# Two mixture-of-experts layers: stationary gate/up weights in the routed stage, another way to fill the slot table, row loads up front, shared-expert units between row turns

## The edit

- Slot table: GpSimd copies the default entry into the SBUF tile `slot_info`, and SyncE writes that tile to DRAM in one DMA; the zero rows are written by SyncE too. ScalarE issues no DMA any more.
- Row stage: all 16 row loads are issued at the start, each with a semaphore of its own; four buffers `xnb` of normalised rows instead of two; the writes of normalised rows are issued after all loads. ScalarE makes one copy of the turned rows instead of two, and the router's matmuls read it.
- Six shared units (and the down halves that belong to them) stand between the row turns, not four; the routing steps are placed by unit; `hidden` has two buffers.
- Routed stage: ScalarE copies the gate and up weights of the tile's expert into a fixed place (`staged`, in rows of `x_all` that are done with). TensorE takes 128 x 128 blocks of these as stationary and moves the turned rows (128 columns), so that the product comes out turned; `hs`, the four transposes and ScalarE's copy of them are gone. Gate and up have two pairs of PSUM banks.

```diff
+ROUTE_AT = {"logits": 6, "steps": (6, 7, None, 10, 11, 12, 13, 14), "prefix": 10, "ex": 9}
+UNIT_AT = {"pe": {4 + 2 * k: k for k in range(6)}, "act": {5 + 2 * k: k for k in range(6)}, "dve": {6 + 2 * k: k for k in range(5)}}
 # sync
+            for g in range(4, GROUPS):
+                load_group(g)
...
+            sp.wait_ge(s_filled, 1)
+            sp.dma_start(slots_p, slot_info[:, :, :]).then_inc(s_fill, 16)
...
+            for g in range(GROUPS):
+                keep_group(g)
 # scalar
-            act.dma_start(slots_p,
-                          const[:, C_FILL:C_FILL + ENTRY].unsqueeze(1).broadcast_to([P, SLOT_TILES, ENTRY])).then_inc(s_fill, 16)
-            act.dma_start(dst_t[TT], const[:, C_ZERO:C_ZERO + D]).then_inc(s_spare, 16)
-            act.dma_start(normed_t[TT], const[:, C_ZERO:C_ZERO + D]).then_inc(s_zeros, 16)
-                nc.scalar.activation(sg[:, :], pG[:, :], ACT.Silu).then_inc(Q["sg"], 1)
-                act.wait_ge(Q["ht"], i + 1)
-                nc.scalar.activation(hT[:, :], pH[:, :], ACT.Copy).then_inc(Q["hT"], 1)
+            def stage(i, q, half):
+                if half == 0:
+                    wait(act, R["u"], i - 1)
+                e = act.value_load(tile_expert[0:1, bass.ds(i, 1)], min_val=0, max_val=E - 1)
+                nc.scalar.activation(staged[:, q, half * UP:(half + 1) * UP], Wf[:, bass.ds(e * EXPERT + half * UP, UP)],
+                                     ACT.Copy).then_inc(R["staged"], 1)
+            def routed(i, q):
+                more = not isinstance(i, int) or i + 1 < SLOT_TILES
+                if more:
+                    stage(i + 1, 1 - q, 0)
+                act.wait_ge(R["g"], i + 1)
+                wait(act, R["h"], i)
+                nc.scalar.activation(sg[:, :], gate_up(q)[0][:, :], ACT.Silu).then_inc(R["sg"], 1)
+                if more:
+                    stage(i + 1, 1 - q, 1)
 # tensor, routed stage
-                for bank, at, s in ((pG, 0, "g"), (pU, UP, "u")):
-                    for c in range(DC):
-                        last = nc.tensor.matmul(bank[:, :], xT[:, c * P:(c + 1) * P], expert(e, at + c * H, H),
-                                                start=(c == 0), stop=(c == DC - 1))
-                    last.then_inc(Q[s], 1)
+            def up(i, q):
+                pe.wait_ge(R["staged"], 2 * (i + 1))
+                pe.wait_ge(R["xT"], i + 1)
+                wait(pe, R["h"], i - 1)
+                for bank, at, s in zip(gate_up(q), (0, UP), ("g", "u")):
+                    for b in range(HC):
+                        for c in range(DC):
+                            last = nc.tensor.matmul(bank[:, b * P:(b + 1) * P], staged[:, q, at + c * H + b * P:at + c * H + (b + 1) * P],
+                                                    xT[:, c * P:(c + 1) * P], start=(c == 0), stop=(c == DC - 1))
+                    last.then_inc(R[s], 1)
-                for k in range(HC):
-                    last = nc.tensor.transpose(pH[:, k * P:(k + 1) * P], hs[:, k * P:(k + 1) * P], ident)
-                last.then_inc(Q["ht"], 1)
 # vector, routed stage
-                nc.vector.tensor_tensor(hs[:, :], sg[:, :], pU[:, :], ALU.mult).then_inc(Q["h"], 1)
+                nc.vector.tensor_tensor(hT[:, q, :], sg[:, :], gate_up(q)[1][:, :], ALU.mult).then_inc(R["h"], 1)
```

More of the change, by code:

```diff
@@ L165, in moe @@
         xT = sb("xT", [P, DC * P])
-        hidden = sb("hidden", [P, HC, SG * P])
+        hidden = [sb("hidden", [P, HC, SG * P]), spare]
         ys2 = sb("ys2", [P, 2, 2, D])
         sg = sb("sg", [P, H])
-        hs = sb("hs", [P, H])
-        hT = sb("hT", [P, HC * P])
+        hT = sb("hT", [P, 2, HC * P])
         ys = sb("ys", [P, 2, D])
@@ L183, in moe @@
         s_bias = sem("bias")
-        s_w = [sem(f"w{e}") for e in range(E + 1)]
+        s_wu = sem("wu")
+        s_wd = sem("wd")
+        s_w = [sem(f"w{e}") for e in range(E)]
+        s_filled = sem("filled")
         s_fill = sem("fill")
         s_spare = sem("spare")
-        s_xin = [sem(f"xin{q}") for q in range(2)]
+        s_xin = [sem(f"xin{g}") for g in range(GROUPS)]
         s_nhalf = sem("nhalf")
@@ L194, in moe @@
         s_tr = sem("tr")
-        s_xTr = sem("xTr")
         s_xTa = sem("xTa")
@@ L198, in moe @@
         s_L = sem("L")
-        s_kept = [sem(f"kept{q}") for q in range(2)]
+        s_kept = [sem(f"kept{q}") for q in range(NB)]
         s_zeros = sem("zeros")
@@ L240, in over_tiles @@
             pairs = (n - 1 - head) // 2
-            with eng.Fori(head // 2, head // 2 + pairs) as j:
-                step(j * 2, 0)
-                step(j * 2 + 1, 1)
+            first = head // 2
+            for a, b in ((first, PAUSE // 2), (PAUSE // 2, first + pairs)) if pause else ((first, first + pairs),):
+                if pause and a > first:
+                    pause()
+                with eng.Fori(a, b) as j:
+                    step(j * 2, 0)
+                    step(j * 2 + 1, 1)
             for i in range(head + 2 * pairs, n):
@@ L251, in _, with load_group, load_expert, keep_group @@
         def _(sp):
+            def load_group(g):
+                sp.dma_start(x_all[:, g * RG:(g + 1) * RG, :], src_g[g]).then_inc(s_xin[g], 16)
+            def load_expert(e):
+                sp.dma_start(W[:, e, :], weights["moe"][e]).then_inc(s_w[e], 16)
+            def keep_group(g):
+                sp.wait_ge(s_norm, RG * (g + 1))
+                sp.dma_start(normed_g[g], xnb[:, g % NB, :, :]).then_inc(s_kept[g % NB], 16)
+            def store(i):
+                sp.wait_ge(S["ys"], i + 1)
+                sp.dma_start(dst_g[i], ys2[:, i % 2, :, :]).then_inc(S["store"][i % 2], 16)
@@ L261, in keep_group @@
[L261 to L286, removed]
@@ L308, in _ @@
             pool.memset(nhalf[:, :], -0.5).then_inc(s_nhalf, 1)
+            pool.wait_ge(s_const, 16)
+            nc.gpsimd.tensor_copy(slot_info[:, :, :],
+                                  const[:, C_FILL:C_FILL + ENTRY].unsqueeze(1).broadcast_to([P, SLOT_TILES, ENTRY])).then_inc(s_filled, 1)
+            for k in range(K):
+                nc.gpsimd.tensor_copy(entries[:, k, :, ID:ID + 1], const[:, C_TOKEN:C_TOKEN + TT].unsqueeze(2)).then_inc(s_entry, 1)
             pool.wait_ge(s_nhalf, 1)
@@ L349, in _ @@
             pool.wait_ge(s_zeros, 16)
-            for q in range(2):
-                pool.wait_ge(s_kept[q], 8 * GROUPS)
+            for q in range(NB):
+                pool.wait_ge(s_kept[q], 16 * (GROUPS // NB))
             for i in range(SLOT_TILES + LAG):
@@ L404, in shared, with silu @@
[L404 to L408, removed]
+            def silu(k):
+                act.wait_ge(S["g"], k + 1)
+                wait(act, S["h"], k)
+                nc.scalar.activation(sg[:, :], gate_up(k)[0][:, :], ACT.Silu).then_inc(S["sg"], 1)
+            for g in range(GROUPS):
+                act.wait_ge(s_tr, g + 1)
+                nc.scalar.activation(turned[:, g // 2, :, g % 2 * RG * P:(g % 2 + 1) * RG * P],
+                                     (pX, pC)[g % 2][:, :].rearrange("p (c n) -> p c n", c=DC), ACT.Copy).then_inc(s_xTa, 1)
+                if g in UNIT_AT["act"]:
+                    silu(UNIT_AT["act"][g])
@@ L409, in shared @@
+            for k in range(len(UNIT_AT["act"]), SHARED_UNITS):
+                silu(k)
+                if k == ROUTE_AT["ex"]:
                     act.wait_ge(s_diff, 1)
                     nc.scalar.activation(ex[:, :], r1[:, :], ACT.Exp).then_inc(s_ex, 1)
[L411 to L415, removed]
+            def stage(i, q, half):
[4 more added lines that the diff above has]
+                                     ACT.Copy).then_inc(R["staged"], 1)
@@ new lines, in routed @@
+            def routed(i, q):
[7 more added lines that the diff above has]
+                    stage(i + 1, 1 - q, 1)
+            act.wait_ge(s_map, 1)
+            for e in range(E - 1):
+                act.wait_ge(s_w[e], 16)
@@ L417, in _ @@
+            act.wait_ge(S["ys"], 2 * STAGED_GROUPS)
+            stage(0, 0, 0)
+            stage(0, 0, 1)
+            over_tiles(act, SLOT_TILES, routed, pause=lambda: act.wait_ge(s_w[E - 1], 16))
         @block.tensor
@@ L427, in logits, with shared_up @@
                                                 router[:, c, :], start=(c == 0), stop=(c == DC - 1))
                 last.then_inc(s_lg, 1)
-            def shared_up(g, b):
-                wait(pe, S["h"], g * HC + b - 1)
-                for bank, at, s in zip(gate_up(b), (0, UP), ("g", "u")):
+            def shared_up(k):
+                g, b = k // HC, k % HC
+                if k == 0:
+                    pe.wait_ge(s_wu, 16)
+                pe.wait_ge(s_xTa, 2 * (g + 1))
+                wait(pe, S["h"], k - 1)
+                for bank, at, s in zip(gate_up(k), (0, UP), ("g", "u")):
@@ L434, in shared_up, with shared_down @@
                     for c in range(DC):
                         at_c = at + c * H + b * P
```

(231 more changed lines are left out.)

111 lines of the change are left out of this document (38 added, 73 removed).

## The program it belongs to

```python
def moe(x):                                   # x is already layer-normed
    shared = (silu(x @ sw1) * (x @ sw3)) @ sw2
    logits = x @ router_w.T + experts_bias
    rw, sel = top_k(logits, 2)
    rw = softmax(rw)
    out = sum(rw[k] * ((silu(x @ w1[sel[k]]) * (x @ w3[sel[k]])) @ w2[sel[k]]) for k in (0, 1))
    return out + shared
x = x + 0.5 * moe(layernorm(x))
x = x + mamba(layernorm(x))                   # not touched by the change
x = x + 0.5 * moe(layernorm(x))
```

## The kernel as it stood

| what | value |
|---|---|
| time, median of 3 runs | 2642.31 us (2639.78 to 2648.07) |
| the profiled execution, its own time | 2639.98 us |
| its span | 2638.2 us |
| TensorE matmul (PE) busy | 2214.9 us, 84% |
| VectorE (DVE) busy | 1511.2 us, 57% |
| GpSimd (POOL) busy | 1334.9 us, 51% |
| ScalarE (ACT) busy | 938.1 us, 36% |
| mean granted TensorE clock | 0.921 of full speed |
| row and shared stages of a, up to the first turn of routed rows | 0 to 248 us |
| routed stage of a | 248 to 668 us |
| second MoE (c) | about 1970 to 2638 us |

### Profiler output for the unedited kernel

The page is one execution under the profiler, slowest core; times in us unless marked ns, Lnnn a source line. Parts: engine busy times, 40 slices in busy tenths (PEclk is TensorE's granted clock), DMA queues, the critical chain, the costliest instruction groups (busy, mean ns, idle before and its releaser), DMA issues. The chain is left out here.

```text
span 2638.2 us, 31926 instructions
## 1 busy us (share of the span) xinstructions
PE 2214.9 (84%) x8476; PEld 1358.1 (51%) x8477; DVE 1511.2 (57%) x2256; ACT 938.1 (36%) x1775; POOL 1334.9 (51%) x1098
## 2 busy tenths in 40 slices
PE   7698999999557686877878786876768899999998
PEld 5355666666233444544454544444536465666665
DVE  5211222222189999999999999999724312222222
ACT  3110221112255464655656464655332111111121
POOL 1071444444157777686867677686301352444443
PEclk8899999999779698999979898997988899999999
DMA  6923222222211111111111111011029622222222
GB/s 159 92 97 125 44 44 44 45 45 43 59 38 34 36 41 45 37 33 48 34 49 33 41 41 45 29 48 33 29 69 123 124 73 67 44 46 44 45 44 34
DMA packets 113434, 145.22 MB, mean 55 GB/s; under 512 B 32800, under 2 KB 88800, under 8 KB 110880
## 3 DMA queue, kind: packets, MB, share of 16 engines
q1 hardware_dynamic: 62880, 105.61, 12.9%
q0 software_dynamic: 31360, 37.38, 8.8%
q10 hardware_dynamic: 19072, 0.82, 3.4%
HBM read 103.12 MB, written 40.65 MB: 54 GB/s over the span
## 5 line engine op out<-in xcount | busy, mean ns | idle before, releaser
L1063 POOL TENSOR_TENSOR b_dB<-b_dtz,b_Bn 128x512 f32<-128x512 f32 x512 | 673.0, 1320 | 319.4 <-DVE b_h L1455 257.8
L1455 DVE TENSOR_TENSOR_SCAN b_h<-b_dA,b_state,b_dB 128x512 f32<-128x512 f32 x512 | 651.5, 1273 | 10.7 <-ACT b_dA L1192 5.2
L1225 PE MATMUL b_pH<-const,b_h 128*128 128x128 f32 x2048 | 356.3, 305 | 272.4 <-DVE b_acc L1470 217.3
L1192 ACT ACTIVATE b_dA<-b_dt,b_negA 128x512 f32<-128x512 f32 x512 | 352.1, 689 | 428.7 <-DVE b_h L1455 424.4
L1225 PEld LDWEIGHTS b_pH<-const,b_h 128*128 128x128 f32 x2048 | 258.7, 155 | 456.1 <-issue 201.5
L1470 DVE SCALAR_TENSOR_TENSOR b_acc<-b_pH,b_C,b_acc 128x512 f32<-128x512 f32 x480 | 351.1, 732 | 20.5 <-PE b_pH L1225 20.2
L343 POOL DMA_INDIRECT x<-a_ys,a_slot_ids x71 | 112.4, 1584 | 154.9 <-DVE a_ys L736 140.3
L343 POOL DMA_INDIRECT out<-c_ys,c_slot_ids x71 | 112.4, 1582 | 155.0 <-DVE c_ys L736 140.5
L707 DVE TENSOR_TENSOR c_hs<-c_sg,c_pU 128x512 f32<-128x512 f32 x71 | 48.8, 687 | 240.5 <-PE c_pU L484 240.5
L707 DVE TENSOR_TENSOR a_hs<-a_sg,a_pU 128x512 f32<-128x512 f32 x71 | 48.8, 687 | 239.2 <-PE a_pU L484 239.2
L484 PE MATMUL a_pG<-Wa,a_xT 128*128 x284 | 138.9, 612 | 0.8 <-DVE a_xT L701 0.6
(11 more groups left out here) (267 smaller groups left out, 3585.4 us busy)
## 6 DMA issues: line engine op xcount, KB each, us to landing
b_Bn<-b_rows SPq DMA_DIRECT2D x128, 256.0 KB, 3.3
Wa<-moe SPq DMA_DIRECT2D x9, 1536.0 KB, 7.4
Wc<-moe SPq DMA_DIRECT2D x9, 1536.0 KB, 7.5
a_x_all<-x SPq DMA_DIRECT2D x16, 256.0 KB, 2.9
normed_a<-a_xnb SPq DMA_DIRECT2D x16, 256.0 KB, 2.4
x<-a_ys SPq DMA_DIRECT2D x16, 256.0 KB, 2.3
b_xf<-x SPq DMA_DIRECT2D x8, 512.0 KB, 3.9
b_xb<-x SPq DMA_DIRECT2D x8, 512.0 KB, 4.0
```

The lines of the kernel that those rows point to most:

```text
L1063: g.tensor_tensor(dB[:, u % B_BUFS, :], dtz[:, q, k, :], Bn[:, n % 2, :], ALU.mult).then_inc(s_dB, 1)
L1192: a.activation(dA[u % A_BANKS][:, :], dt[:, q, k, :], ACT.Exp, scale=negA[:, k * N + n:k * N + n + 1]).then_inc(s_dA, 1)
L1225: last = t_.transpose(bank[:, i * P:(i + 1) * P], part, ident)
L1455: v_.tensor_tensor_scan(h[:, n % H_BUFS, k, :], dA[u % A_BANKS][:, :], dB[:, u % B_BUFS, :], initial=state[:, n, k:k + 1], op0=ALU.mult, o ...
```

## Forecast, written ahead of the run

Both MoE parts were taken as bound by TensorE. Shared-stage stalls 38 us, earlier routed start 12 us and routed stage 64 us summed to 114 us saved, so about 2527 us, range 2490 to 2570 us.

## On the chip

New time over old: 0.9533, so faster.

The changed kernel takes 2520.94 us (median of 4 runs, 2518.06 to 2524.56); the kernel before took 2645.19 us (2639.78 to 2648.62) beside it. The ratio is 0.9533, with a 95% interval of 0.951 to 0.9556: 124 us less. The profiled execution spans 2516.3 us.

The account below looks back on a forecast made before the run.

Parts of the forecast that it names:

- ScalarE's queue behind the fill: Shared stage, both MoEs: the DMA after the fill held ScalarE's gates; TensorE's stalls of 22.47 and 15.82 us go, 38 us.
- the earlier start of the routed stage: Before the routed stage: two more units in the row stage and earlier routing, 6 us per MoE, 12 us.
- the routed stage, forecast at 64 us: Routed stage of both MoEs: each tile of 5.88 us saves 0.45 us, over 71 tiles x 2, 64 us.
- The transposes: Routed stage, each tile: the turn of the hidden product goes, 0.44 us.
- the loop's gap of 0.09 us: Routed stage, each tile: most of this gap was to stay.
- their 3.44 us should stay if the weight loads stay hidden: Routed stage, gate and up: 16 blocks of 128 columns instead of 4 of 512, same column passes, unchanged 3.44 us.
- The rival: Routed stage: 32 exposed weight loads per tile add 3.8 us, 545 us over 142 tiles, near 3070 us; one in twenty.
- The fifth group's wait: Row stage: writes of normalised rows queue behind all loads, so the fifth group waits, giving back part of the earlier start.

## Review

### Why the prediction was right, and which terms were off

**The main cause of the outcome, in two halves.** Of the 122 us between 2642.68 (the kernel before beside the four runs) and 2520.94, the routed stage with stationary weights brought 54.9 us (with the old routed stage put back the kernel took 2575.84 us), and the form of the slot fill 41.8 us (added alone to the kernel before: 2600.88 us). Loading the slot table back and making the row numbers on GpSimd brought 14.2 us (2586.68 us with both), and the rest of the new row and shared stages 10.8 us. The four add up to the whole by construction; what each run isolates is its step, and the 54.9 us may be off by some 2.5 us, as the changed kernel was timed beside 2645.19 us.

**Right: ScalarE's queue behind the fill.** The forecast was that the fill's next DMA held ScalarE, that ScalarE held the gates, and that both waits of TensorE, 22.47 and 15.82 us, would go. With only the form of the fill changed they went, and the kernel took 41.8 us less. Two readings lead there: VectorE's row names ScalarE's activation as what it waited for, and ScalarE's own queue has an issue of 40.72 us just ahead of it (58.49 to 99.21).
```profile
100.44 0.69 DVE L575 TENSOR_TENSOR a_hidden<-a_sg,a_pU 128x512 f32<-128x512 f32 x1 [33.23 <-ACT a_sg L374]
```
With the old form put back into the changed kernel, where SyncE issues it, SyncE's next issue took 34.12 us and the kernel 2596.28 us, 75 us more: what blocks is the form of the fill, not ScalarE's place in the order. The Trainium skill, page "DMA: Bandwidth & Descriptors", section "Why a DMA increments its semaphore by 16 and not by 1", says that one descriptor moves one contiguous run of the last dimension. The trace agrees as far as packets show it: in the stretch around the fill 9392 packets passed ScalarE's queue with the fill in runs of 8 bytes, and 432 with one run per partition, for the same 0.34 MB; the 8960 that went are 70 runs in each of 128 partitions.

**Mis-sized: the earlier start of the routed stage, forecast at 12 us, measured at 25.** The forecast counted units moved into the row stage and an earlier routing. It left out a wait that stood in its own rows: TensorE's first turn of routed rows had waited 6.21 us for a gather (4.04 us in the second MoE), as the row numbers came from VectorE behind its last shared sums. With the table loaded back and the numbers made on GpSimd, 14.2 us came off. What the forecast did count came to 10.8 us. Part of that is likely speed: in the kernel before the last four row groups had no units between them, and eight router matmuls took 1.71 us there (start 50.23, at a granted clock of 0.51 of full speed from 49.52 to 60.86) against 0.96 us just before; in the changed kernel sixteen take 1.91 us at 70.17, the last ones of the stage.
```profile
47.55 0.96 PE L426 MATMUL a_pL<-a_router,a_xTr 128*128 128x8 f32 x8
...
50.23 1.71 PE L426 MATMUL a_pL<-a_router,a_xTr 128*128 128x8 f32 x8
```
How the 10.8 us divide between this and the moved units was not tried.

**Mis-sized: the routed stage, forecast at 64 us, measured at 54.9.** The transposes went as forecast, 0.44 us a tile, and the loop's gap of 0.09 us went too, which the forecast had left in; why it went is not shown. But the step "their 3.44 us should stay if the weight loads stay hidden" failed by a little: gate and up take 3.57 us (223.42 to 226.99). A pair of load and 128 moving columns comes every 0.112 us (1.785 us for 16), where 512 columns had taken 0.43 us, 0.107 us per 128. 0.14 us over 142 tiles is 20 us. So a tile saves 0.44 and 0.09 less 0.14 us, 0.39 us, where the forecast had 0.45: 55 us over 142 tiles. The Trainium skill, page "TensorE: Matmul & The Clock Gate", section "Back-to-back issue gap", says that in a stream of load and matmul pairs the spacing is set by both operations; the trace agrees as far as the sign goes (0.112 us against 0.107 with a quarter of the loads). Loads are now busy for 183.0 of 190 us of the routed stage (400 to 590 us), where they were for 122.7 of 200 us before: hidden, but with hardly any room left. That the loads cause the 0.14 us is argued from these rows, not tried.

**The rival did not come.** Weight loads fully exposed were to add 3.8 us to a tile; 0.14 us is what came. (The 3.8 us came from the busy time of eight router matmuls, 0.96 us; from their start at 28.11 to the next row at 28.93 it is 0.82 us, which would make 3.3 us.) The evidence named against it was the right one: four transposes with a load each had already run at 0.11 us a piece.

**The fifth group's wait came and cost little.** As the forecast said, four buffers of normalised rows, whose writes queue behind all row loads, made VectorE wait 7.68 us for the fifth group's buffer, and TensorE 5.69 us:
```profile
24.47 1.12 PE L467 MATMUL a_pX<-const,a_xnb 128*128 128x128 f32 x4 [5.69 <-DVE a_xnb L570]
```
The kernel before had waited 3.21 and 1.02 us for normalised rows in its own row stage, so the net is small.

The gain came out some 7 us above the forecast 114 us: 3.5 us more on the fill (41.8 against 38.3), 13 us more on the earlier start, 9 us less on the routed stage. The time is 6 us under the forecast one (whose sum, 114 us from 2642.31, gives 2528 us and not 2527). That it came so close is partly luck: two terms missed by 9 and 13 us in opposite directions.

### What to carry to other kernels

When an engine that computes also issues DMAs, read its queue rows: an issue of tens of microseconds can be the bill for the DMA ahead of it. Laying the data out in SBUF first, so that each partition is one run, removed it on both engines that issued it here (next issue 0.55 us on ScalarE, 0.61 us on SyncE), while the old form on SyncE handed the wait to what was next in line. When data are needed at a stage's border, ask which engine makes the last link of their chain and what stands ahead of it in that engine's list; here a load of the table behind ScalarE's last unit and a cast of 0.19 us behind VectorE's last sums held a gather whose table had been complete for 30 us. A matrix product that has to be turned afterwards can be had turned by swapping the stationary and the moving operand; count the extra weight loads, and not at nothing: here they came with 4% more time for gate and up.

### What was not expected of the hardware

A DMA of 71 KB in pieces of 8 bytes took 48.8 us to land, and another engine's load of 1536 KB, issued 3.6 us behind it, took 43.0 us. The load issued at 103.25 us, shortly before the fill had landed, took 9.1 us, and with the fill in runs of 568 bytes such loads took 6.8 us. In the second MoE a load issued 0.1 us ahead of the fill took 10.2 us, so the order of issue seems to matter; that was not tried. And the blocked issue is not the slow DMA's own: the fill's issue took 0.61 us on ScalarE and 1.26 us on SyncE, the next one 40.72 and 34.12 us.

A wait of some microseconds cost more than its length. In the kernel before TensorE waited 6.21 us ahead of the routed stage, with a granted clock of 0.71 of full speed in the wait, and the first tile's gate rows then took 3.78 us at a granted clock of 0.50, the lower of its two levels (1.2 GHz):
```profile
249.21 3.78 PE L484 MATMUL a_pG<-Wa,a_xT 128*128 x4 [0.60 <-DVE a_xT L701]
```
With the row numbers made on GpSimd the wait was 0.98 us, the granted clock stayed at 1.00 (2.4 GHz), and the same rows took 1.98 us.
